# Linear-attention decoder layer: output products in two row tiles, a new order of the normalisation, and a last substitution shared by two engines

### What does this kernel compute?

```python
x = x + attn(layernorm(x))      # q, k, v, z = x @ W; causal convolution of 4 taps, silu; q, k normalised
#   per token: state = state * g; delta = beta * (v - k.state); state += k x delta; o = q.state
#   out = (rmsnorm(o) * (1 + norm_w) * silu(z)) @ W_out
x = x + xattn(layernorm(x), ctx, ctx)   # softmax over (q^T k) of 256 x 256, then times v
x = x + ffn(layernorm(x))       # w1, w2 ternary by 0.7 * mean|w|, exact gelu, biases
```

### What was edited?

The output products become two row tiles of 64 partitions (sequences 2j and 2j+1 of a quad), each into a bank of its own. P is half as wide: both sequences of a tile share a pair of column blocks, which a parity mask (0 or 1 for each partition) separates; it is kept in two buffers and computed right after the lower blocks. The order of columns in the output banks changes, and squares and gates write through a strided view. GpSimd's `factors` is gone: VectorE normalises in eight instructions that multiply by the row factor and the column factor. GpSimd's sum of squares moves from the end of a period to the start of the next but one. The third convolution is not split any more. The first unit of z is projected ahead of `sums`. In the last step VectorE takes over the substitution from row 11 on. The means of |w| move from VectorE to ScalarE, the ternary weights from VectorE to GpSimd, and the load of w1 waits for the normalisation only.

```diff
+HAND = 11
-        p1 = sb("p1", [P, REP, QUADS, QB * SEQ])
-        p2 = sb("p2", [P, REP, QUADS, P])
+        p1 = sb("p1", [P, 2, REP, QUADS, 2 * SEQ])
+        p2 = sb("p2", [P, 2, REP, QUADS, 2 * HALF])
 # sync
-                sp.wait_ge(s_p, 16 * NK)
-                sp.dma_start(w1, io["w1"]).then_inc(s_ff, 16)
+                sp.wait_ge(s_kqn, 8 * NK)
+                sp.dma_start(w1, io["w1"]).then_inc(s_ff[0], 16)
 # gpsimd
-                for s in range(HALF - 1):
+                for s in range(HAND if n.last() else HALF - 1):
...
             def period(n, before=None, two=None):
-                factors(n)
+                if two is not None:
+                    sum_squares(two)
                 if not n.last():
                     split(n.next())
                 substitute(n)
-                if before is not None:
-                    sum_squares(before)
...
             schedule(pool, period)
+            pool.wait_ge(s_sub, SUBS * NK)
+            sum_squares(Step(NK - 2))
+            def ternary(i):
+                pool.wait_ge(s_wt, 2 + 3 * i)
+                nc.gpsimd.tensor_scalar(wtmp, w, wsum[:, 4 + i:5 + i], None, ALU.is_le).then_inc(s_wt, 1)
+                pool.wait_ge(s_wt, 3 + 3 * i)
+                nc.gpsimd.tensor_scalar(w, w, wsum[:, 2 + i:3 + i], None, ALU.is_ge).then_inc(s_wt, 1)
+                pool.wait_ge(s_wt, 4 + 3 * i)
+                nc.gpsimd.tensor_tensor(out, w, wtmp, ALU.subtract).then_inc(s_wt, 1)
+            ternary(0)
             sum_squares(Step(NK - 1))
+            ternary(1)
 # scalar, after the last period
+            for i, w in enumerate((w1, w2)):
+                act.wait_ge(s_ff[i], 16)
+                nc.scalar.activation(wtmp, w.rearrange("p a b -> p (a b)"), ACT.Abs, accum_out=wsum[:, i:i + 1]).then_inc(s_wts, 1)
 # vector
+            def final_substitution(n):
+                substitute(n, range(HAND, 21))
+                add_out(Step(NK - 2), (0,))
+                substitute(n, range(21, 25))
+                add_out(Step(NK - 2), (1,))
+                substitute(n, range(25, HALF - 1))
+                add_out(Step(NK - 2), (2, 3))
...
             def normalize(n):
-                dve.wait_ge(s_fac, n.lin(2, 2))
+                dve.wait_ge(s_row, n.lin(1, 1))
                 dve.wait_ge(s_kq, n.lin(1, 1))
-                nc.vector.tensor_tensor(kq1[:], kq1[:], inv1, ALU.mult).then_inc(s_kqn, 1)
-                nc.vector.tensor_tensor(kq2[:, 0:QUADS * 2 * HALF], kq2[:, 0:QUADS * 2 * HALF], inv2, ALU.mult).then_inc(s_kqn, 1)
+                for half, (kq, inv) in enumerate(((kq1v, inv1v), (kq2v, inv1v[:, :, :, HALF:]))):
+                    for q in range(QUADS):
+                        nc.vector.scalar_tensor_tensor(kq[:, q], kq[:, q], inv_rowsv[:, q, half, 0:1], inv[:, q],
+                                                       ALU.mult, ALU.mult).then_inc(s_kqn, 1)
...
-            def p_blocks(n, r, seqs):
+            def p_blocks(n):
+                if n.at_least(2):
+                    dve.wait_ge(s_o, n.lin(4, -4))
+                for r in range(REP):
+                    dec = decay[:, n.lin(1), r]
+                    for c in range(2):
+                        nc.vector.scalar_tensor_tensor(p1[:, n.slot, r, :, c * SEQ:(c + 1) * SEQ], kq1v[:, :, 0], parity[c],
+                                                       dec[:, :, 0:2 * HALF], ALU.mult, ALU.mult).then_inc(s_p, 1)
+                        nc.vector.scalar_tensor_tensor(p2[:, n.slot, r, :, c * HALF:(c + 1) * HALF], kq2v[:, :, 0], parity[c],
+                                                       dec[:, :, 2 * HALF:], ALU.mult, ALU.mult).then_inc(s_p, 1)
...
             def period(n, before=None, two=None):
...
                 inverse_rows(n)
-                convolve(n, 3, (2, 1))
+                convolve(n, 3)
                 normalize(n)
                 diagonal_blocks(n)
-                convolve(n, 3, (0,))
                 lower_blocks(n)
...
+                p_blocks(n)
                 if before is not None:
                     right_side(before)
...
                 if before is not None:
                     gate_output(before, 0)
-                    p_blocks(n, 0, (0, 1, 2))
                     gate_output(before, 1)
-                    p_blocks(n, 0, (3,))
-                    p_blocks(n, 1, range(QB))
...
-            add_out(Step(NK - 2))
+            final_substitution(Step(NK - 1))
             thresholds()
-            ternary(0)
             right_side(Step(NK - 1))
-            ternary(1)
 # tensor, in solve
-                for u in range(4):
...
-                    for g in range(2):
-                        q = 2 * h + g
-                        out = o_bank[u][:, g * QT:(g + 1) * QT]
-                        ins = mm(out, u1[:, r, q], p1[:, r, q], start=True, stop=False)
...
-                        ins = mm(out.rearrange("p (b t) -> p b t", t=SEQ)[:, :, HALF:], u2[:, r, q],
-                                 p2[:, r, q].rearrange("p (b t) -> p b t", t=HALF), start=False, stop=True)
-                    ins.then_inc(s_o, 1)
+                for r in range(REP):
+                    pe.wait_ge(s_p, n.lin(8, 4 * r + 4))
...
+                    for q in range(QUADS):
+                        for j in range(2):
+                            rows = slice(j * SEQ, (j + 1) * SEQ)
+                            ins = mm(o_bank[2 * r + j][:, q * P:(q + 1) * P], u1[rows, r, q], p1[rows, n.slot, r, q],
+                                     start=(q == 0), stop=False, tile_position=(j * SEQ, 0), skip_group_check=True)
...
+                    for q in range(QUADS):
+                        for j in range(2):
+                            rows = slice(j * SEQ, (j + 1) * SEQ)
+                            ins = mm(o_bank[2 * r + j][:, q * P:(q + 1) * P].rearrange("p (b t) -> p b t", t=SEQ)[:, :, HALF:],
+                                     u2[rows, r, q], p2[rows, n.slot, r, q].rearrange("p (b t) -> p b t", t=HALF),
+                                     start=False, stop=True, tile_position=(j * SEQ, 0), skip_group_check=True)
+                            if q == QUADS - 1:
+                                ins.then_inc(s_o, 1)
 # tensor, in period
+                if before is not None:
+                    project_z(before, (0,))
                 sums(n)
                 project(n, (6, 7))
                 if before is not None:
-                    project_z(before, (0, 1))
+                    project_z(before, (1,))
```

More of the change, by code:

```diff
@@ L34 @@
 EARLY = 4
-NCONST = 4 * P + HALF + 3
+HAND = 11
+NCONST = 4 * P + HALF + 5
 class Step:
@@ L83, in program @@
         eps5d = consts[:, 4 * P + HALF + 2:4 * P + HALF + 3]
+        parity = [consts[:, 4 * P + HALF + 3 + c:4 * P + HALF + 4 + c] for c in range(2)]
         x_hi, x_lo = (sb(n, [P, KC, TOK], F32R) for n in ("x_hi", "x_lo"))
@@ L143, in program @@
         xq = vt[:].rearrange("p a b c d -> p (a b c d)").rearrange("p (t d) -> p t d", d=D)
-        zf, pf = z[:].rearrange("p c t -> p (c t)"), p1[:].rearrange("p a b c -> p (a b c)")
+        zf, pf = z[:].rearrange("p c t -> p (c t)"), p1[:].rearrange("p s a b c -> p (s a b c)")
         probs = [s.rearrange("p (b e d) -> p b e d", b=2, e=2) for s in (zf[:, 0:4 * D], zf[:, 4 * D:8 * D], pf[:, 0:4 * D])]
@@ L154, in program @@
         wsum = small[:, 64:72]
-        result = p1[:].rearrange("p a b c -> p (a b c)").rearrange("p (t d) -> p t d", d=D)
+        result = p1[:].rearrange("p s a b c -> p (s a b c)").rearrange("p (t d) -> p t d", d=D)
         banks = [ctx.enter_context(nc.psum_tensor(f"bank{b}", [P, BANK], F32)) for b in range(8)]
@@ L171, in program @@
         sumsv = sums_bank[:].rearrange("p (g c t) -> p g c t", g=QUADS, c=2)
-        inv1, inv_rows, inv2 = rn[:, 0, 0:512], rn[:, 0, 512:768], rn[:, 0, 768:1024]
+        inv1, inv_rows = rn[:, 0, 0:512], rn[:, 0, 512:768]
         inv1v = inv1.rearrange("p (g c t) -> p g c t", g=QUADS, c=2)
         inv_rowsv = inv_rows.rearrange("p (g h s) -> p g h s", g=QUADS, h=2)
-        inv2v = inv2.rearrange("p (g c t) -> p g c t", g=QUADS, c=2)
         scr_a = nc.dram_tensor("scr_a", (PARTS, QB, HALF, HALF), F32).ap()
@@ L204, in program @@
         s_row = sem("s_row")
-        s_fac = sem("s_fac")
         s_kqn = sem("s_kqn")
@@ L224, in program @@
         s_op, s_opa = sem("s_op"), sem("s_opa")
-        s_ff, s_tl = sem("s_ff"), sem("s_tl")
+        s_ff, s_tl = [sem(f"s_ff{i}") for i in range(2)], sem("s_tl")
         s_sst, s_rst, s_x1 = sem("s_sst"), sem("s_rst"), sem("s_x1")
@@ L255, in natural, with pair @@
             return ap[:, g * QT:(g + 1) * QT].rearrange("p (b h t) -> p h b t", b=QB, h=2)
+        def pair(ap, j):
+            return ap.rearrange("p (q j t) -> p q j t", q=QUADS, j=2)[:, :, j]
         def solve_order(ap, g):
@@ L294, in tail_loads @@
             def tail_loads():
-                sp.wait_ge(s_p, 16 * NK)
-                sp.dma_start(w1, io["w1"]).then_inc(s_ff, 16)
```

(102 more changed lines are left out.)

### What did one profiled run look like?

How to read it: one execution, slowest core, us unless ns; L and a number is a source line. 1 busy time by engine, 2 the same in 40 slices (tenths; PEclk the granted TensorE clock), 3 DMA queues, 4 the chain that set the end, 5 groups by cost and what they waited for, 6 DMA issues and landing times. The chain is left out here.

```text
span 886.5 us, 16233 instructions
## 1 busy us (share of the span) xinstructions
PE 758.6 (86%) x4818; PEld 606.8 (68%) x4818; DVE 634.1 (72%) x1212; ACT 507.5 (57%) x903; POOL 538.5 (61%) x1098
## 2 busy tenths in 40 slices
PE   5967969998999899989998999899989998656788
PEld 4535556877777778776877787778777776555368
DVE  4999399776777677767676767686768675736684
ACT  3676737583848384838483848384838483111762
POOL 4514758585858585858585858585858584831200
PEclk9987989999999999999999999999999999868879
DMA  3102130404040404040404040404040303610001
GB/s 116 33 0 61 24 97 13 108 15 106 14 105 12 106 15 104 13 106 12 106 12 107 12 107 12 107 12 107 12 107 13 84 14 84 237 31 0 1 1 48
DMA packets 119794, 50.38 MB, mean 57 GB/s; under 512 B 104656, under 2 KB 109008, under 8 KB 119376
## 3 DMA queue, kind: packets, MB, share of 16 engines
q1 hardware_dynamic: 119760, 49.96, 23.5%
HBM read 40.51 MB, written 9.44 MB: 56 GB/s over the span
## 5 line engine op out<-in xcount | busy, mean ns | idle before, releaser
L381 POOL TENSOR_TENSOR sub_t<-sub_a,sub_x 128x126 f32<-128x126 f32 (+22 forms) x496 | 183.5, 370 | 170.8 <-DMA sub_a<-scr_a 133.2
L772 DVE SCALAR_TENSOR_TENSOR arena<-bank,w_tap,arena 128x504 f32<-128x504 f32 (+2 forms) x384 | 254.4, 726 | 17.7 <-ACT arena L495 14.7
L383 POOL TENSOR_TENSOR sub_x<-sub_x,sub_t 128x126 f32<-128x126 f32 (+22 forms) x496 | 192.2, 388 | 38.9
L1016 PE MATMUL bank<-x_hi,w_split 128*128 128x512 f32 x512 | 193.3, 426 | 9.1 <-DVE p L820 5.2
L1016 PEld LDWEIGHTS bank<-x_hi,w_split 128*128 128x128 f32 x512 | 99.9, 195 | 47.9 <-DVE arena L772 12.6
L1160 PE MATMUL bank<-w_out,core 128*128 128x256 f32 x512 | 119.5, 382 | 1.6 <-DVE core L847 1.5
L495 ACT ACTIVATE arena<-bank,w_tap 128x512 f32<-128x512 f32 x128 | 86.1, 686 | 56.0 <-PE bank L1016 55.9
L1016 PE MATMUL bank<-x_hi,wz_split 128*128 128x512 f32 x256 | 92.7, 426 | 29.3 <-DVE arena L772 29.3
L1160 PEld LDWEIGHTS bank<-w_out,core 128*128 128x128 f32 x512 | 95.7, 190 | 16.6 <-DVE core L847 1.7
L531 ACT ACTIVATE z<-bank 128x512 f32<-128x512 f32 x64 | 36.6, 597 | 118.1 <-PE bank L1016 117.9
L1016 PE MATMUL bank<-x_lo,w_split 128*128 128x512 f32 x256 | 102.8, 402 | 0.0
(11 more groups left out here) (153 smaller groups left out, 1417.7 us busy)
## 6 DMA issues: line engine op xcount, KB each, us to landing
w_raw<-in_w_qkv SPq DMA_DIRECT2D x16, 512.0 KB, 4.6
sub_a<-scr_a SPq DMA_DIRECT2D x32, 256.0 KB, 3.8
w_out<-in_w_out SPq DMA_DIRECT2D x16, 257.0 KB, 4.1
wz_raw<-in_w_z SPq DMA_DIRECT2D x16, 256.0 KB, 3.6
sub_x<-in_eye SPq DMA_DIRECT2D x16, 256.0 KB, 2.8
scr_a<-a_diag SPq DMA_DIRECT2D x16, 256.0 KB, 3.5
scr_x<-sub_x SPq DMA_DIRECT2D x32, 128.0 KB, 2.9
xinv<-scr_x SPq DMA_DIRECT2D x64, 64.0 KB, 2.2
```

The lines of the kernel that those rows point to most:

```text
L381: nc.gpsimd.tensor_tensor(sub_t[:, 0:c, 0:r], a_col, x_row, ALU.mult).then_inc(s_sub, 1)
L383: nc.gpsimd.tensor_tensor(sub_x[:, 0:c, s + 1:], sub_x[:, 0:c, s + 1:], sub_t[:, 0:c, 0:r], ALU.subtract).then_inc(s_sub, 1)
L772: ins = nc.vector.scalar_tensor_tensor(out, pre, w_tap[n.slot][:, blk * TAPS + tap:blk * TAPS + tap + 1], out, ALU.mult, ALU.add)
L1016: ins = mm(out, split[:, a, col(kc)], x[:, kc, x_cols], start=(k == 0), stop=(k == len(terms) - 1))
```

### How fast was the old version?

| | |
|---|---|
| measured time, median of 3 | 887.69 us (884.85 to 888.3) |
| the profiled execution | 888.58 us, span 886.5 us |
| busy share | TensorE 86%, VectorE 72%, ScalarE 57%, GpSimd 61% |
| granted TensorE clock, mean | 0.948 |
| steady step, from one sum of squares on GpSimd to the next | 683.31 to 727.66 us: 44.35 us |
| busy in 564 to 608 us (44 us) | TensorE 40.65, VectorE 31.86, ScalarE 27.82, GpSimd 31.70 us; granted clock 1.00 |
| busy in 608 to 652 us | TensorE 39.38 us; granted clock 0.96 |
| output products (L1136, L1140) | 8 pairs a step; pairs begin at 703.80, 704.45, 705.11 us: 0.65 us each |
| P blocks on VectorE (L818, L820) | 8 of 0.42 us and 8 of 0.28 us a step |
| last substitution on GpSimd | ends at 778.69 us |

### What was expected?

TensorE was taken to bound the steady steps, busy about 40 of every 44 us. About 5 us a step over 14 to 15 steps, plus 10 us at the end, gave 888 - 73 - 10 = 805 us, range 785 to 832.

### Faster or slower?

Faster: a run takes 2.6% less time than it did.

The changed kernel took 863.71 us (861.91 to 865.29) beside 886.99 us before on the same chip: ratio 0.974, 95% interval 0.971 to 0.977. It is faster, by 23 us where 82 were forecast, a good quarter. The profiled span fell from 886.5 to 860.1 us.

A forecast was written before the change was run, and what follows sets the result against it.

The forecast's parts named there:

- TensorE bounds the steady steps ... and the rest is waits: Steady steps: TensorE is busy about 40 of every 44 us, the rest waits; the change gains about 5 us a step.
- the convolution's wait: Steady step: TensorE's wait of 2.2 us for the last convolution tap, behind GpSimd's squares and factors, should vanish.
- the wait ahead of the sums: Steady step: projecting z ahead of the sums should hide most of TensorE's 1.2 us wait there.
- the slow-clock stretch behind the long wait: Steady step: a short stretch at granted clock 0.96 after TensorE's wait costs about 1 us and should go with it.
- Output products: Steady step on TensorE: overlapping row tiles gain 1 us of 5.2, despite 32 short products with twice the weight loads.
- a wait for squaring and gating: Steady step: the faster output products then wait for squaring and gating, which gives back their 1 us gain.
- the shared last substitution: Kernel's end: VectorE takes 20 of 31 substitution steps, bringing the last inverse, awaited 12.31 us by TensorE, about 10 us earlier.
- GpSimd's ternary passes ... have room before the FFN: Kernel's end: the ternary passes moved to GpSimd are slow but have room before the FFN; no cost counted.

### Why was the prediction right in sign and wrong in size?

The forecast was 805 us, range 785 to 832; the kernel takes 863.7. The main cause: a steady step is set by the substitution's round trip (GpSimd, and DRAM through SyncE's in-order queue), not by TensorE. That trip became 2.0 us shorter, 44.4 to 42.4, and TensorE's savings beyond it turned into a wait of some 3 us a step for the inverse. Three runs show it. The new order of GpSimd's and VectorE's work alone, in the kernel before, took 862.9 us, as much as the whole change. Adding 1.8 us of TensorE work a step to the changed kernel cost 1.4 us in all (865.1 us). Letting ScalarE issue the store of the blocks, past SyncE's queue, brought 22 us (841.3 us).

- "TensorE bounds the steady steps ... and the rest is waits" was the step that failed: it subtracted all of TensorE's gaps, 5 us a step, where 2.0 were to be had. TensorE was busy 40 of 44 us, but its wait was the far end of a loop: substitution, 4.9 us of squares and 1.7 us of factors on GpSimd, normalisation, store of the blocks, load, substitution. I read the chain rightly and then took the gaps away as if nothing else came round once a step. From the end of one substitution to the store of the next blocks passed 8.5 us before (683.38 to 691.85). Beside that chain lay another in SyncE's queue, the way back of the inverse, which took 6.1 to 6.5 us (577.73 to 584.25 after). Removing the first uncovers the second, and 2 us are left of the 5 I counted. TensorE is not far behind: with the store on ScalarE's queue a step took 41.0 us on average, and in one of 42.4 us TensorE was busy for 42.0.
- That the convolution's wait and the wait ahead of the sums would vanish was right: neither is among TensorE's waits afterwards. Of their 3.4 us a step, 2.8 came back as the wait for the inverse (11.3 us in four steps).
- That the slow-clock stretch behind the long wait would go, worth 1 us a step, was wrong for the whole change: the granted clock, taken over a step, was below 1.00 in five of ten steps before (0.96, TensorE busy 41.3 us against 39.9) and in six of ten after (0.92 or 0.96). With the new order alone it was 1.00 in nine of ten steps, and the first eight of them took 42.2 us each, where they take 42.4 with the whole change. So the term was worth at most some 0.3 us a step, because TensorE did not set the step.
- Output products: I counted 1 us gained of 5.2, given back to a wait for squaring and gating. They take 3.7 (two heads of 1.83), so 1.5 us gained. No such wait is among TensorE's; the gain went into the wait for the inverse. It is worth next to nothing here: with the first half of the products issued twice, which makes them about as long as before (2.72 us a head), the kernel took 865.1 us. The Trainium skill's page "TensorEngine Tiling (Array Packing)", section "Theoretical Speedup", puts two row tiles at up to twice the speed; this trace has 5.2 / 3.7 = 1.4 times for the same number of columns.
- Tail, the shared last substitution: it ended 11.9 us sooner after its blocks were stored (30.6 for 42.6 us), in line with the 10 I gave it. What I missed is the price: "GpSimd's ternary passes ... have room before the FFN" looked at who needs the weights, not at what stands behind them in GpSimd's queue. The last sum of squares stood behind 15.4 us of passes and started some 3.6 us late, and two VectorE instructions beside later passes were stretched by 1.2 and 4.2 us. That is 9.0 of the 10.6 us lost between the last substitution and the end. With the ternary weights on VectorE again 9.1 us of them came back, and the kernel took 855.8 us.

Of the 82 us forecast, 72 were to come from 14 to 15 steps at 5 us and 10 from the tail. The steps up to the 15th gave 25 (20.2 and 4.9) and the tail 1.3 in the spans.

### What carries over to other kernels?

A wait on the busiest engine is worth its length only if nothing else that recurs in each step needs that time. Before subtracting gaps, follow every loop from one step to the next, DMA queues and their order of issue included, and take the longest as the floor: an issuing engine that waits for X delays every later transfer that was ready. When work moves to an idle engine, look at what stands behind it in that engine's queue as well as at who needs its output.

### What did the runs show of the hardware?

A pass over 128 x 2048 float32 with one scalar for each partition took GpSimd 5.44 us, and VectorE 1.29 us where the ternary weights were put back on it. The substitution's instructions of 128 x 126 elements took 0.41 us on GpSimd and 0.29 us on VectorE, which took over the last rows in the last step.

VectorE's residual (L929, two SBUF inputs) took 0.45 us alone and 4.67 us when it started 0.1 us behind GpSimd's 4.50 us instruction; they ended within 0.3 us of each other. The Trainium skill's page "SBUF — State Buffer", section "SBUF: two separate sides", has the shared port pair as an exclusive lock held for the whole instruction, against which a VectorE instruction with two SBUF inputs blocks while GpSimd's reads SBUF. That instruction agrees. Another, which began within GpSimd's pass from 773.53 to 778.97 us, took 1.67 us and ended inside it, and the next (778.11) took its usual 0.45 us inside it too, so not every overlap in this trace shows the full block. Spans on GpSimd are rough in this profile.
